# A fused gated-attention and ternary-FFN layer: the prefix stage of the kernel is rearranged

**Profiler page.** One profiled execution on the slowest core, in us unless ns is written; L12 is line 12 of the kernel. 1 busy time (PEld: TensorE's weight loads), 2 busy tenths in 40 slices (PEclk: granted clock), 3 DMA queues, 4 the chain that ended last, 5 costly groups with the idle time before them and its releaser, 6 DMA issues.

```text
span 1517.9 us, 24194 instructions; the slowest of 8 cores (1485.6 to 1517.9 us)
## 1 busy us (share of the span) xinstructions
PE 1358.4 (89%) x7996; PEld 701.5 (46%) x7996; DVE 867.5 (57%) x1475; ACT 651.4 (43%) x1082; POOL 195.8 (13%) x225
## 2 busy tenths in 40 slices
PE   2666899878889988888898899999999999999999
PEld 1223344345556555555555344444444444444444
DVE  2455556338776667777777355554455445555543
ACT  1555322457788887877775211111111111111120
POOL 1000000011221111211212011111111011001110
PEclk9899999989999999999999999999999999999999
DMA  9898999716676766676752932323322233332322
GB/s 152 203 213 183 226 251 277 209 33 192 196 225 231 200 177 198 193 215 204 230 175 71 352 97 57 77 63 77 76 56 64 70 77 77 77 72 61 77 49 56
DMA packets 193690, 219.69 MB, mean 145 GB/s; under 512 B 125856, under 2 KB 146336, under 8 KB 192416
## 3 DMA queue, kind: packets, MB, share of 16 engines
q1 hardware_dynamic: 187664, 197.18, 48.2%
q0 software_dynamic: 5904, 20.97, 5.9%
HBM read 167.78 MB, written 29.36 MB: 130 GB/s over the span
## 4 chain that ended last, share of the span: by engine, by line
PE 64%; DMA 13%; DVE 8%; ACT 7%; issue 6%; SPq 2%; POOL 1%; DVEq 0%; ACTq 0%; POOLq 0%
PE ps L265 62%; DMA stg<-wgT 4%; DMA stg<-wuT 3%; DMA xin<-xp 2%; DMA wf<-wfT 2%; ACT b_ok L282 1%; SPq L310 1%; PE ps L270 1%; DVE STf L299 1%; ACT stg L282 1%; DVE part L418 1%; DMA xin<-xr 1%; DVE b_ok L285 1%; DVE stB L461 1%; ACT b_wo L282 1%
## 5 line engine op out<-in xcount | busy, mean ns | idle before, releaser
L265 PE MATMUL ps<-wgu,xnTb 128*128 128x512 fp8e4 x2048 | 447.3, 380 | 6.8 <-DVE gu L285 6.8
L265 PEld LDWEIGHTS ps<-wgu,xnTb 128*128 128x128 bf16 x2048 | 200.4, 98 | 248.8 <-issue 9.2
L282 ACT ACTIVATE sg<-ps,ccol 128x512 f32<-128x512 f32 x128 | 86.0, 684 | 424.1 <-PE ps L265 423.0
L265 PE MATMUL ps<-wd,qT 128*128 128x512 fp8e4 x960 | 209.6, 379 | 0.0
L285 DVE TENSOR_TENSOR gu<-ps,sg 128x512 f32<-128x512 f32 x128 | 88.3, 690 | 187.9 <-PE ps L265 178.7
L265 PEld LDWEIGHTS ps<-wd,qT 128*128 128x128 bf16 x960 | 94.0, 98 | 113.2
L282 ACT ACTIVATE stg<-stg,wsc 128x1024 f32<-128x1024 f32 x96 | 109.7, 1145 | 38.8 <-DMA stg<-wuT 17.3
L461 DVE TENSOR_SCALAR stB<-stg 128x1024 fp8e4<-128x1024 f32 x96 | 69.1, 719 | 67.7 <-ACT stg L282 59.1
L418 DVE TENSOR_REDUCE part<-stg 128x1 f32<-128x1024 f32 x64 | 77.5, 1218 | 48.6 <-DMA stg<-wgT 28.4
L265 PE MATMUL ps<-wf,xnTa 128*128 128x512 bf16 x256 | 65.4, 415 | 39.4 <-DMA wf<-wfT 27.4
L303 POOL CAST b_s<-STf 128x512 bf16<-128x512 f32 x64 | 45.7, 716 | 421.7 <-DVE STf L299 419.8
(11 more groups left out here) (139 smaller groups left out, 1933.8 us busy)
## 6 DMA issues: line engine op xcount, KB each, us to landing
stg<-wgT SPq DMA_DIRECT2D x64, 512.0 KB, 6.8
stg<-wuT SPq DMA_DIRECT2D x64, 512.0 KB, 6.2
stg<-wdT SPq DMA_DIRECT2D x64, 512.0 KB, 5.1
xin<-xr SPq DMA_DIRECT2D x32, 512.0 KB, 4.6
xin<-xp SPq DMA_DIRECT2D x16, 512.0 KB, 5.8
gu_s<-stB SPq DMA_DIRECT2D x64, 128.0 KB, 5.7
at_s<-b_wo SPq DMA_DIRECT2D x32, 256.0 KB, 2.2
wgu<-gu_s POOLq DMA_DIRECT2D x8, 1024.0 KB, 17.4
```

Source lines behind the costliest of these rows:

```text
L265: return pe(lambda e: e.matmul(out=out, lhsT=lhsT, rhs=rhs, start=start, stop=stop, skip_group_check=True), *toks, mark=mark)
L282: return sc(lambda e: e.activation(out=out, in_=in_, func=func, **kw), *toks)
```

**Starting point.**

| what | value |
|---|---|
| median of three runs | 1513.44 us |
| profiled execution, its time | 1519.48 us |
| span of the slowest core (core 7) in it | 1517.9 us |
| spans of the other cores | 1485.6 to 1512.5 us |
| TensorE busy, share of the span | 89% |
| VectorE / ScalarE / GpSimd busy | 57% / 43% / 13% |
| DMA traffic | 219.69 MB, mean 145 GB/s |

**Task.**

```python
q, k, v = silu(xn @ Wq.T), silu(xn @ Wk.T), silu(xn @ Wv.T)
f = log_sigmoid(xn @ Wf.T) / 8
s = 1 - exp(f)
S  = S  * exp(f)[..., None, :] + k[..., :, None] * s[..., None, :]   # step1, in time order
ok = q @ S;   qv = softmax(ok)
S2 = S2 * exp(f)[..., :, None] + s[..., :, None] * v[..., None, :]   # step2
o  = silu(qv @ S2)
att = rms_norm(o) * g_w @ Wo.T
ffn = bitlinear(silu(bitlinear(x, w_gate)) * bitlinear(x, w_up), w_down)
# bitlinear: weights rounded to -1/0/1 times mean(|w|), activations to int8 per row
out = x + att + ffn
```

**Patch.** In the first part of the prefix the transposing DMA is replaced by eight TensorE transposes into PSUM bank 6 or 7 and one VectorE copy (`a_tr`, `a_tc`). The decay product of turn j is emitted two turns later (`a_w`). `wf` is loaded in two column halves of four pieces, over eight DMA slots instead of four, and the first-half projections of chunks 0 and 1 come first. Background tiles start in turn 12 instead of 3, their first loads in turns 8 to 11 instead of 2. The two 16-step loops of the second part become one run of 32 steps (`a2_kv`, `a2_sum`), a step's sum behind the next step's projections, also over the change of halves. All state copies are on ScalarE (before: half on VectorE). The last sum comes behind the gate projection of chunk 0, and the state transposes go to the end of chunk 0's beginning. Eight background calls (`bg`) are put among chunk 0's first operations; with ScalarE then the engine of the sums, some of their tiles are sums on ScalarE and the rest quantizations. In all 75 tiles stand in front of the 15 turns of the own rows, 76 before.

```diff
@@ -138,7 +138,7 @@
         slots = {}
         for n in (["x0", "x1", "t0", "t1", "st0", "st1", "st2", "st3", "qs0", "qs1", "qs2", "qs3",
                    "a0", "a1", "o0", "o1", "o2", "o3", "y0", "y1", "q0", "q1", "q2", "q3", "wd", "gw"]
-                  + ["mw%d" % i for i in range(4)]
+                  + ["mw%d" % i for i in range(8)]
                   + ["wl%d" % i for i in range(8)]):
             slots[n] = Slot(n)
             keys.append(n)
@@ -512,10 +512,19 @@
         def mixer_weight(dst, src, kc, *toks):
             n = mwn[0]
             mwn[0] += 1
-            return dma("mw%d" % (n % 4), gp, dst[:, kc * 1024:(kc + 1) * 1024],
+            return dma("mw%d" % (n % 8), gp, dst[:, kc * 1024:(kc + 1) * 1024],
                        src[kc * 128:(kc + 1) * 128, :], *toks)
 
-        wf_t = [mixer_weight(wf, ap_wf, kc) for kc in range(8)]
+        def wf_piece(h, q):
+
+            n = mwn[0]
+            mwn[0] += 1
+            hs = slice(h * 512, (h + 1) * 512)
+            return dma("mw%d" % (n % 8), gp, v3(wf, 8)[:, 2 * q:2 * q + 2, hs],
+                       ap_wf[q * 256:(q + 1) * 256, hs].rearrange("(k p) c -> p k c", p=128))
+
+        wf_h = [[wf_piece(h, q) for q in range(4)] for h in range(2)]
+        wf_t = wf_h[0] + wf_h[1]
         wk_t = []
         wv_t = []
         wq_t = []
@@ -536,9 +545,41 @@
             if i < NP:
                 ln_stats(("p", i), mra[:, (i % 4) * 2:(i % 4) * 2 + 2])
 
+        tr_tok = [None, None]
+
+        def a_tr(i):
+
+            if i >= NP:
+                return
+            d = X[("p", i)]
+            b = i % 2
+            for kc in range(8):
+                q = tr(banks[6 + b].bf[:, kc * 128:(kc + 1) * 128],
+                       xnb[b][:, kc * 128:(kc + 1) * 128], d["nb"], k2, tr_tok[b],
+                       mark=(kc == 7))
+            xnb_tok[b] = d["trp"] = q
+
+        def a_tc(i):
+            if i < NP:
+                d = X[("p", i)]
+                d["xnT"] = tr_tok[i % 2] = cp(dv, xnTc(15 - i), banks[6 + i % 2].bf, d["trp"])
+
+        def a_f(i, h):
+            c = 15 - i
+            for kc in range(8):
+                q = mm(pairF[i % 2][h].ap, xnTc(c)[:, kc * 128:(kc + 1) * 128],
+                       wf[:, kc * 1024 + h * 512:kc * 1024 + (h + 1) * 512],
+                       kc == 0, kc == 7, X[("p", i)]["xnT"], wf_h[h][kc // 2],
+                       pf_tok[i % 2], mark=(kc == 7 and h == 1))
+            return q
+
         def a_apply(i):
             if i < NP:
-                ln_apply(("p", i), i % 2, xnTc(15 - i), "t%d" % (i % 2))
+                d = X[("p", i)]
+                b = i % 2
+                d["nb"] = ts(dv, xnb[b], xin[b], d["dst"][:, 0:1], ALU.subtract, d["rs"],
+                             xnb_tok[b], s2=d["dst"][:, 1:2], op1=ALU.mult)
+                xin_tok[b] = d["nb"]
             if i + 2 < NP:
                 ln_load(("p", i + 2), ap_xp, 15 - (i + 2), i % 2)
             elif i < NP:
@@ -554,35 +595,49 @@
             a_stats(i)
             a_rstd(i)
             a_apply(i)
+            a_tr(i)
+            a_tc(i)
         a_stats(2)
         a_rstd(2)
-        ds_free = None
         ds_t = None
+
+        def a_w(j):
+
+            if j >= 0:
+                w_t[j] = stt(wall[:, (15 - j) * 1024:(16 - j) * 1024], a_e0[1], 1.0, a_ds,
+                             ALU.subtract, ALU.mult, A[j]["w"], rev=True)
+                ds_fr[0] = w_t[j]
+
+        ds_fr = [None]
         for i in range(NP + 1):
             if i < NP:
                 c = 15 - i
                 a = A[i] = {}
                 pr = pairF[i % 2]
                 a_apply(i + 2)
-                for h in range(2):
-                    for kc in range(8):
-                        p = mm(pr[h].ap, xnTc(c)[:, kc * 128:(kc + 1) * 128],
-                               wf[:, kc * 1024 + h * 512:kc * 1024 + (h + 1) * 512],
-                               kc == 0, kc == 7, X[("p", i)]["xnT"], wf_t,
-                               pf_tok[i % 2], mark=(kc == 7 and h == 1))
+                if i != 1:
+                    a_f(i, 0)
+                if i == 0:
+                    a_f(1, 0)
+                p = a_f(i, 1)
+                a_tr(i + 2)
                 b = i % 2
                 t = act(a_e0[0], pr[2], AF.Exp, p, A[i - 1]["sp"] if i else None,
                         scale=-1.0)
+                if i + 3 < NP:
+                    ln_stats(("p", i + 3), mra[:, ((i + 3) % 4) * 2:((i + 3) % 4) * 2 + 2])
+                a_w(i - 2)
+                a_tc(i + 2)
                 pf_tok[b] = t
                 a["sp"] = act(a_sp[i % 3], a_e0[0], AF.Ln, t, sp_tok[i % 3],
                               bias=1.0)
-                if i + 3 < NP:
-                    a_stats(i + 3)
-                    a_rstd(i + 3)
+                a_rstd(i + 3)
                 if i < 8:
                     wk_t.append(mixer_weight(wk, ap_wk, i, p))
                 else:
                     wv_t.append(mixer_weight(wv, ap_wv, i - 8, p))
+            if i == NP:
+                a_w(i - 2)
             if i >= 1:
                 j = i - 1
                 b = j % 2
@@ -596,16 +651,14 @@
                            mark=True)
                 if j > 0:
                     sp_tok[(j - 1) % 3] = [p, e1]
-                e1 = act(a_e0[1], a_sp[j % 3], AF.Exp, sp_j, ds_free, scale=-0.125)
-                ds_t = act(a_ds, pr[2], AF.Exp, p, ds_free, scale=-0.125)
-                w_t[j] = stt(wall[:, (15 - j) * 1024:(16 - j) * 1024], a_e0[1], 1.0, a_ds,
-                             ALU.subtract, ALU.mult, ds_t, e1, rev=True)
-                ds_free = w_t[j]
-            if i >= 3:
+                e1 = act(a_e0[1], a_sp[j % 3], AF.Exp, sp_j, ds_fr[0], scale=-0.125)
+                ds_t = act(a_ds, pr[2], AF.Exp, p, ds_fr[0], scale=-0.125)
+                A[j]["w"] = [ds_t, e1]
+            if i >= 12:
                 bg(1)
-            if i == 2:
-                for k in range(4):
-                    bg_load(k)
+            if 8 <= i < 12:
+                bg_load(i - 8)
+        a_w(NP - 1)
         for c in range(2):
             ln_stats(("o", c), mr[:, 2 * c:2 * c + 2])
             ln_rstd(("o", c))
@@ -617,7 +670,7 @@
             banks[b].put(pf_tok[0])
             banks[2 + b].put(pf_tok[1])
             banks[4 + b].put(ds_t)
-            banks[6 + b].put()
+            banks[6 + b].put(tr_tok[b])
         ringP = Ring(banks[0:4])
         misc[0] = ringP
         kv_tok = [xnb_tok[1], None]
@@ -657,57 +710,56 @@
             bk.put(t)
             s1b_t[2 * g] = s1b_t[2 * g + 1] = t
 
-        for q in range(2):
-            kv = {}
-            for i in range(NP + 1):
-                if i < NP:
-                    c = 15 - i
-                    res = []
-                    for wt, wtok, o in ((wk, wk_t, 0), (wv, wv_t, 256)):
-                        bk = ringP.take()
-                        for kc in range(8):
-                            p = mm(bk.ap, xnTc(c)[:, kc * 128:(kc + 1) * 128],
-                                   wt[:, kc * 1024 + q * 512:kc * 1024 + (q + 1) * 512],
-                                   kc == 0, kc == 7, wtok, bk.freed, mark=(kc == 7))
-                        t = act(heads(kv2[i % 2], 2, o), v3(bk.ap, 2), AF.Silu, p,
-                                kv_tok[i % 2])
-                        bk.put(t)
-                        res.append(t)
-                    kv[i] = res
-                if i >= 1:
-                    j = i - 1
-                    c = 15 - j
-                    b = j % 2
-                    wc = wall[:, c * 1024 + q * 512:c * 1024 + (q + 1) * 512]
-                    for g in range(4):
-                        p2 = mm(banks[4 + g].ap, wc[:, g * 128:(g + 1) * 128],
-                                kv2[b][:, (g // 2) * 512:(g // 2 + 1) * 512], j == 0,
-                                j == NP - 1, kv[j], w_t[j], s_free[g], mark=(g == 3))
-                    kv_tok[b] = p2
-                    if i < NP or q == 0:
-                        bg(2)
-                    if q == 0 and i % 2 == 0:
-                        wq_t.append(mixer_weight(wq, ap_wq, i // 2 - 1, p2))
+        def a2_kv(n):
+            q, i = n // NP, n % NP
+            res = []
+            for wt, wtok, o in ((wk, wk_t, 0), (wv, wv_t, 256)):
+                bk = ringP.take()
+                for kc in range(8):
+                    p = mm(bk.ap, xnTc(15 - i)[:, kc * 128:(kc + 1) * 128],
+                           wt[:, kc * 1024 + q * 512:kc * 1024 + (q + 1) * 512],
+                           kc == 0, kc == 7, wtok, bk.freed, mark=(kc == 7))
+                t = act(heads(kv2[n % 2], 2, o), v3(bk.ap, 2), AF.Silu, p, kv_tok[n % 2])
+                bk.put(t)
+                res.append(t)
+            kv[n] = res
+            return p
+
+        def a2_sum(n):
+            q, j = n // NP, n % NP
+            c = 15 - j
+            b = n % 2
```

(51 more changed lines are left out.)

**After the run.** Run time went down by 2.8%.

The change took the kernel to 1474.76 us (median), against 1515.44 us for the kernel before in the same comparison: ratio 0.9722, interval 0.9701 to 0.9744, so 40.7 us by the medians. The profiled execution has spans of 1451.2 to 1473.2 us; its slowest core is core 0 (before: core 7).

The account below looks back on a forecast made before the run. The prediction took TensorE as the engine that sets the end, starved in the first 330 us, with later work shifting whole. Its terms, 19 + 4 + 6 + 5 - 4 = 30 us saved, gave 1483 us, range 1467 to 1500.

Parts of the forecast that it names:

- the right waits: Part 1 of the prefix: TensorE waits 26.9 us for ScalarE's decay exponential and 12.0 us for the transposing DMA, 38.9 us.
- the three pieces that aim at them: Part 1: transposes on TensorE, later decay product and later background tiles, aimed at 38.9 us of TensorE's waits.
- 30 us of TensorE's waits go: Part 1: of 38.9 us waiting for the decay exponential and the transposing DMA, 30 us should go.
- 11 us of transposes come back: Part 1: eight added TensorE transposes a turn cost 7 to 18 us over 16 turns, 11 us expected.
- 19 were forecast: Part 1: about 19 us net, from 30 us of waits removed and 11 us of added transposes.
- Starting on the first half of the weights gives 4 us: Start of part 1: of TensorE's 27.4 us wait for the first weights, an estimated 4 us more goes.
- 6 us in part 2: Part 2: the 4.6 us wait for first k and v and 2.8 us idle at the change of halves go: 6 us.
- 5 us ahead of chunk 0: In front of chunk 0: TensorE idles 8.5 of 20 us; projecting before the last sum should save 5 us.
- 4 us given back: Part 2 and before chunk 0: less time for background bytes, a mid-run scale and eight ScalarE calls may cost 4 us.
- 23 were forecast: Part 1: 19 us net from waits less transposes, plus 4 us from starting on the first half of the weights.
- 11 were: Part 2 and the beginning of chunk 0: savings of 6 us and 5 us, before the 4 us given back.
- The rival, that the background limits part 2 and ends slower: Part 2: background holds TensorE at the scale and ScalarE before chunk 0 over 30 us, about 1522 us; slower 0.04.

**Why the prediction was right, and why its sum was too small.**

The prediction gave 1483 us, between 1467 and 1500, and faster with a chance of 0.91. Measured were 1474.76 us; the gain was 40.7 us where 30 were summed up.

**The main cause.** Part 1 of the prefix ran in two rings of nearly equal length, background tiles lengthened both, and the change broke both. One is the loop of the x loads: a chunk's buffer is free only when it is normalized, then come the issue of the transposing DMA, the next load, its statistics and the next normalization. The other is a ring of VectorE and ScalarE in their program order, through the decay product. With the product put back in its turn the second ring was left, 6.1 us a turn, and 17 us of the gain were lost; with the product alone made late on the old kernel the first was left, 12.6 us and more for two turns, and part 1 ended only 8.3 us earlier; with the transposes alone put on TensorE there, the second was left, 6.8 us a turn with its background tile, and part 1 ended 7.6 us earlier. With the background early again in the changed kernel an x load took 6.7 us instead of 4.9 (medians of one core), and part 1 ended 13.6 us later. With the transposes on TensorE, the late product and the late background together on the old kernel, part 1 ended 36.5 us earlier and the kernel took 0.978 of its time; the whole change reached 37.5 us in part 1 and 0.9722. Where no ring holds, a turn is TensorE's own work, 4.9 us. What the late background brings alone was not measured.

**What the prediction had of this.** It named the right waits and the three pieces that aim at them, but added the waits up as if each could go by itself, and did not see that one ring stands just behind the other. That did no harm only because the change makes all three pieces at once.

**"30 us of TensorE's waits go, 11 us of transposes come back."** The first number was right: between the first and the last projection of part 1 TensorE stood idle 30.6 us before and 0.5 us with the three pieces (means of the eight cores; on core 7, whose waits the prediction read, 35.5 and 0.1 us). The second was too high: the chain shows eight transposes at 0.45 us in nearly every turn, 7.2 us in 16, and because they overlap the matmuls beside them they lengthened TensorE's busy time by 4.0 us.

**The term that was missing: the matmuls themselves got shorter.** Only TensorE's waits were counted, not its busy time. From the first to the last projection its matmuls were busy 82.1 us before and 73.4 us with the three pieces (means of the eight cores; core 7: 80.0 and 73.6), 8.7 us less for the same matmuls. The two levels of the clock are 1.2 and 2.4 GHz. Before, with TensorE idle for 5.7 to 8.2 us of each 20 us, the granted clock of such windows was 0.77 to 0.99, and 17.7 us of the busy time fell on the lower level; with the three pieces it was 1.00 throughout. At the full level half of the 17.7 us would go, 8.8 us (estimate from these figures), which is what was measured. So from its first to its last projection part 1 got 30.1 + 8.7 - 4.0, that is 34.8 us shorter, where 19 were forecast; with the first projection 1.7 us earlier this is the 36.5 us measured. The Trainium skill, page "TensorE: Matmul & The Clock Gate", Part 1, says that "the default state is throttled, and activity releases the throttle"; the rows agree, 0.77 to 0.99 with the gaps and 1.00 without.

**"Starting on the first half of the weights gives 4 us."** The first matmul came 10.6 us earlier, but that brought 1 us at the end of part 1: with the weights in full rows and the three other pieces, part 1 ended at 102.4 us instead of 101.4. After its early start TensorE waited for the other pieces of the weights, 5.9 us in five waits on core 0; on core 7 the last of these waits ended at 26.9 us, while with full rows all weights were there at 25.2 us. The early start itself needs both pieces: with the transposing DMA back and the halved weights kept, the first matmul came at 23.9 us, with the transposes and full rows at 24.9, with both at 16.0.

**"6 us in part 2, 5 us ahead of chunk 0, 4 us given back."** Measured 3.2, 3.5 and 3.0 us. The wait for the first k and v did not go (4.6 us before, 2.8 after); the gap at the change of halves did. Ahead of chunk 0, TensorE's wait for the state's cast on GpSimd fell from 6.6 to 1.7 us, and one for ScalarE came instead, where the state copies (2.0 us) and two background tiles (2.1 us) now stand ahead of the exponentials of the first gates. Of TensorE's waits from 185 to 345 us, before (the second line is the change of halves):

```profile
PE ps L270 <- POOL b_s L303: 6.6, 1, 6.6
PE ps L265 <- DVE STf L303: 2.8, 1, 2.8
```

and after, the longest:

```profile
PE ps L265 <- ACT b_df L282: 5.0, 1, 5.0
```

**The sum.** Part 1 brought 37.5 us where 23 were forecast; part 2 and the beginning of chunk 0 together brought 6.7 where 11 were. That the total was 10.7 us off and not 14.5 is luck: the errors had opposite signs.

**The rival, that the background limits part 2 and ends slower.** It did not happen: in part 2 DMA is at 1.01 of its time in the window at the change of halves, and TensorE is busy 19.89 of 20 us all the same.

**What to carry to other kernels.**

When an engine waits, follow the round through the buffers and through the program order of every engine in it, and look for a second round just behind the first: two pieces that bring about 8 us each alone brought 24 together and 36 with a third, so a piece that seems weak alone is not refuted. (The third, the late background, was run only with the others.) Emit an operation that nobody needs soon (here the decay product) behind those that feed the next load. And when gaps on TensorE close, count its busy time anew as well as its waits.

**What the runs showed of the hardware that was not expected.**

A transposing DMA of a 256 KB tile had TensorE waiting until 24.0 us at the start, beside the weight loads, where, with the same halved weights, eight TensorE transposes and a 0.68 us copy let the first matmul go at 16.0 us. Its issue on the queue also holds the loads behind it. The tile's row in the kernel before (times in ns: shortest, median, longest):

```profile
L310 SPq DMA_TRANSPOSE xnTa<-xnb x16: 1221/1240/7137, 9.2 to 131.7; - x16
```

The median issue took 1.24 us of the issuing queue, five of the 16 took 1.8 to 7.1 us, and the x load stood behind it in the chain. The Trainium skill, page "VectorE: DVE Perf Modes", section "Rules for kernel authors", says for a 128x128 transpose to use TensorE if PSUM is acceptable as its destination; this case agrees, since eight cost 0.45 us of TensorE here and the kernel lost 16 us with the transposing DMA put back. But put into the old kernel alone, the transposes brought only 8.5 us: the product and the background had to move as well.
